# A two-layer cross-attention and expert kernel on one core: loads issued inside the norms, norms in four parts, query parts in eight buffers

## The chip, the cores and the metric

The kernel is one program on one core of a Trainium2 chip. The metric is device time in microseconds (us), the median over runs; lower is better. The engines are named as in the profile: PE (matrix), PEld (its weight loads), DVE (vector), ACT (scalar), POOL (GpSimd) and SP (which here only issues DMAs). "SPq", "ACTq" and "PEq" are the sequencers of these engines.

## The reference, cut to what matters

x is 16 batches of 256 tokens by 128 features, ctx_1024 is 16 batches of 1601 keys by 128 features. Two layers run one after the other on x:

```
layer 0:  x = x + cross_attention(layernorm(x), ctx_1024, mask)       # 16 heads of 8
          x = x + experts(layernorm(x))                               # 16 experts, top 4, plus bias rows
layer 1:  x = x + cross_attention(layernorm(x), [ctx_1024, x], mask)  # 2 heads of 64, normed q and k
          x = x + routed_experts(layernorm(x)) + shared_expert(...)   # 32 experts, top 1
```

## The kernel before, in words

The 4096 tokens lie as 32 tiles of 128 tokens in `x_sb`. The program is a row of stages. Each stage opens one `Block`, in which every engine has its own list of instructions; engines meet at a barrier where a block begins and ends, so nothing of a stage starts before all of the stage ahead is done, and that holds for SP as well. Within a block the engines wait for each other by semaphores. `Alloc.start_at_one` adds one to every semaphore of a stage before its block opens, on GpSimd, with a barrier behind it. Six stages call it: the first attention (42 semaphores), the first layer's experts (29), `l1_project` twice (36 each), `l1_other_blocks` (13) and `l1_shared` (6).

**Loads.** `start_loads` is a block of its own in which SP issues a list of DMAs; `await_loads` is a block in which SP waits for them. `load_tokens` loads x in the same way. Ahead of the norms `ln0`, `ln1` and `ln3` there are two, three and two such load blocks.

**`layer_norm`** works in two halves of 16 tiles. DVE takes the statistics of both halves; GpSimd takes the root of each half (a power of -0.5); then DVE norms the even and ACT the odd tiles; where the transposed result is wanted (`ln0`, `ln1`, `ln3`, not `ln2`), PE transposes groups of four tiles and ACT copies them out of PSUM, once it has normed all of its tiles.

**`l0_attention`** opens with a prologue. PE projects the queries in 8 chunks of 512 tokens (`project_queries`), ACT moves a chunk to `whole`, DVE splits it into three bfloat16 parts (`split_queries`, into one of two buffers `parts[:, g % 2]`), and ACT stores the parts to the DRAM tensor `q_parts` (`store_queries`, two DMAs a chunk, one for each batch). The keys of the first batch are projected and split in between. Then DVE clears its state (`alpha`, `m_diff`, `acc`, ..., `ps_o`) and says `state_ready`. PE and ACT wait for that and enter the loop of windows, one window a batch here, 16 in all: the branches of `each_window` are laid out for four key windows, of which one is live. In each window SP issues, once `half_free` and the stored keys allow, 8 DMAs for `k_st` (8 rows of 16 KB each) and 3 for `q_st` (24, 24 and 16 rows), which are the next batch's stacked operands, and then the load of the context after it. PE's first matmul of a window waits for both.

**`l0_router`** computes the 16 logits a token, picks four on DVE, and then adds the experts' bias rows in 8 groups of four tiles: PE transposes the weights into `r_ps_w`, ACT copies them to `wT`, PE multiplies `wT` by `b2` into `r_ps_b`, DVE adds that to x. There is one buffer of each.

## Time and profile before

| | us |
|---|---|
| median of 3 runs (2068.93 to 2070.52) | 2069.53 |
| the profiled execution, its own time | 2069.03 |
| its span | 2067.2 |
| PE busy in it | 1621.6 |
| DVE busy | 1061.9 |
| ACT busy | 864.9 |
| POOL busy | 322.6 |

The profiled execution is 0.5 us below the median, and its span 1.8 us below its own time. Busy times are sums over the whole span; the stages have different limits, so they say little about one stage.

### The profile page before, as it was taken

The page shows a single profiled execution, that of the slowest core. Times are in us where ns is not written, and L with a number is a line of the kernel's source. Part 1 is how long each engine was busy: PE and PEld are TensorE (multiplying, and loading weights), DVE is VectorE, ACT ScalarE, POOL GpSimd, SP SyncE. Part 2 cuts the span into 40 slices and gives each one's busy share as a digit, 9 for nine tenths or more (in the row PEclk, how much of TensorE's full clock was granted, in tenths as well). Part 3 has the DMA queues.
Part 4 walks back from the last instruction along what each step waited for, and adds up shares of the span by engine and source line. Part 5 has one row for each costly group of instructions (what it writes and reads, how often), then busy time and mean ns, then how long its engine had stood idle before and what let it go on. Part 6 is the DMA issues. An engine that isn't in the chain of part 4 may idle for free. (4 is left out here: it accounts for less than half of the span.)

```text
span 2067.2 us, 36846 instructions
## 1 busy us (share of the span) xinstructions
PE 1621.6 (78%) x10831; PEld 1056.7 (51%) x10929; DVE 1061.9 (51%) x3457; ACT 864.9 (42%) x1269; POOL 322.6 (16%) x552
## 2 busy tenths in 40 slices
PE   1429999998899997168999999997366999732697
PEld 1214444444444443156777777775354888631355
DVE  5436767676666664233444444343554656437233
ACT  2315555555555554203444444443343444320222
POOL 1022111111111111102001001000340000010535
PEclk9669999999999999558999999999567999956989
DMA  2224433433334320301110110110001111150232
GB/s 79 70 53 62 58 51 52 62 57 53 45 62 60 55 45 2 97 0 42 47 46 36 50 47 31 51 46 16 1 0 42 47 39 43 55 207 8 76 97 72
DMA packets 79797, 106.57 MB, mean 52 GB/s; under 512 B 12040, under 2 KB 61370, under 8 KB 77558
## 3 DMA queue, kind: packets, MB, share of 16 engines
q1 hardware_dynamic: 65526, 86.35, 19.6%
q10 hardware_dynamic: 11008, 11.54, 1.6%
q0 software_dynamic: 3072, 6.44, 0.9%
q8 instruction: 83, 1.36, 0.3%
q14 instruction: 108, 0.88, 0.2%
HBM read 71.39 MB, written 33.95 MB: 51 GB/s over the span
## 5 line engine op out<-in xcount | busy, mean ns | idle before, releaser
L940 DVE CUSTOM_DVE_ANT_0 masked<-ps_s,mask_bf 128x512 bf16<-128x512 f32 x512 | 344.9, 690 | 146.1 <-PE ps_s L617 90.6
L1454 DVE SCALAR_TENSOR_TENSOR x_sb<-e_ps_y,weight,x_sb 128x128 f32 x512 | 144.2, 344 | 282.8 <-PE e_ps_y L1272 282.8
L1272 PEld LDWEIGHTS e_ps_y<-w,e_hid 128*128 128x128 f32 x2048 | 248.2, 192 | 57.5 <-issue 34.5
L1272 PE MATMUL e_ps_y<-w,e_hid 128*128 128x128 f32 x2048 | 249.3, 275 | 0.0
L1372 ACT ACTIVATE e_hid<-e_ps_h,b 128x512 f32<-128x512 f32 x256 | 173.8, 687 | 166.2 <-PE e_ps_h L1259 159.7
L617 PE MATMUL ps_s<-k_st,q_st 128*128 128x512 bf16 x416 | 160.1, 385 | 88.0 <-issue 45.8
L1259 PE MATMUL e_ps_h<-xlnT,w 128*128 x448 | 210.8, 593 | 0.0
L641 PE MATMUL ps_p<-q_st,k_st 128*128 128x256 bf16 x1048 | 200.5, 273 | 0.0
L829 ACT ACTIVATE probsT<-ps_p 128x1024 f32<-128x1024 f32 x130 | 133.1, 1024 | 95.9 <-PE ps_p L641 95.1
L829 ACT ACTIVATE xln<-ps_p 128x1024 f32<-128x1024 f32 x132 | 135.1, 1024 | 81.9 <-PE ps_p L641 81.1
L641 PEld LDWEIGHTS ps_p<-q_st,k_st 128*128 128x128 bf16 x1048 | 102.8, 98 | 84.7 <-issue 0.7
L617 PEld LDWEIGHTS ps_s<-k_st,q_st 128*128 128x128 bf16 x512 | 49.9, 97 | 171.6 <-DVE m_win L940 94.3
L637 PE MATMUL ps_p<-maskT,ident_bf 128*128 128x512 bf16 x320 | 121.7, 380 | 3.5 <-issue 2.7
L1259 PEld LDWEIGHTS e_ps_h<-xlnT,w 128*128 128x128 f32 x448 | 76.5, 191 | 53.5 <-issue 53.5
L2025 DVE CUSTOM_DVE_ANT_0 b_scores<-b_ps_s,b_neg 128x768 f32<-128x768 f32 x64 | 61.1, 955 | 76.1 <-PE b_ps_s L1906 76.1
L823 ACT ACTIVATE q_st<-ps_p 3x1024 bf16<-3x1024 f32 x65 | 65.9, 1014 | 76.3 <-PE ps_p L628 76.2
L650 PE MATMUL ps_o<-probsT,v 128*9 128x256 f32 x1056 | 82.2, 383 | 5.2 <-DVE m_win L940 0.7
L650 PE MATMUL ps_o<-xln,v 128*9 128x256 f32 x1056 | 81.6, 381 | 4.7
L1905 PE MATMUL b_ps_s<-b_kT,qbd 128*128 128x512 f32 x128 | 67.0, 605 | 17.7 <-DMA b_kT<-kT_scratch 17.7
L214 PE MATMUL ln_pt<-ident,xln 128*128 128x128 f32 x64 | 14.8, 410 | 82.0 <-DVE xln L171 72.5
L637 PE MATMUL ps_p<-mask_kept,ident_bf 128*128 128x512 bf16 x204 | 78.3, 384 | 0.0
L552 POOL TENSOR_TENSOR a_passed<-a_zeros 128x1 f32<-128x1 f32 x64 | 12.3, 193 | 397.7 <-DVE neg_m L962 285.0
(334 smaller groups left out, 2640.0 us busy)
## 6 DMA issues: line engine op xcount, KB each, us to landing
k_st<-k_parts SPq DMA_DIRECT2D x128, 128.0 KB
sorted_x<-e_empty SPq DMA_DIRECT2D x16, 528.0 KB
xln<-sorted_x SPq DMA_DIRECT2D x24, 264.0 KB, 2.9
k_parts<-key_parts SPq DMA_DIRECT2D x16, 384.0 KB, 2.6
q_st<-q_parts SPq DMA_DIRECT2D x32, 192.0 KB
ctx_sb<-in_ctx SPq DMA_DIRECT2D x17, 256.0 KB
e_rows<-in_ctx SPq DMA_DIRECT2D x16, 256.0 KB, 3.1
v_scratch<-e_v_out ACTq DMA_DIRECT2D x16, 256.0 KB, 2.0
```

The source lines that it names most:

```text
L617: pe.matmul(ps_s[j % 2][:], q_st[:, half, h, t * P:(t + 1) * P], k_st[:, half, h, :], start=True, stop=True).then_inc(sem["s_ps"], 1)
L637: pe.matmul(bank, ident_bf[:], mask[:, k, :].unsqueeze(1).broadcast_to([P, 2, S]), start=True, stop=False)
L641: mm = pe.matmul(bank[:, c, :], k_st[:, half, h, k * P:(k + 1) * P], q_st[:, half, h, :], start=False, stop=(c == 1))
L650: mm = pe.matmul(ps_o[32 * i:32 * i + DV, quad % 2, :], v[:, half, k, h, :], probsT[quad % 2][:, k, i, :], start=(k == 0), stop=(k == KT - 1),
L823: act.activation(q_st[SHIFTED, half, 4 * quad:4 * quad + 4, :], ps_p[step % 2][SHIFTED].rearrange("p a (h q) -> p (a h) q", q=S), ACT.Copy ...
L829: act.activation(probsT[quad % 2][:, k].rearrange("p (a h) q -> p a (h q)", a=2), ps_p[step % 2][:], ACT.Exp, scale=SCALE0).then_inc(sem[" ...
L940: dve.tensor_tensor_reduce(masked[:, j % 2, :], ps_s[j % 2][:], mask_bf[:, j // 4, wi, :], 1.0, NO_MAX, ALU.add, ALU.max, m_win[:, c:c + 1 ...
L1259: mm = pe.matmul(ps_h[e % 2][:, half, :], w1[:, e, half * P:(half + 1) * P], xlnT[:, bass.ds(c * CH, CH)], start=True, stop=True)
L1272: mm = pe.matmul(ps_y[e % 2][:, t, :], hid[:, e % 2, half, t * P:(t + 1) * P], w2[:, e, half, :], start=(half == 0), stop=(half == 1))
L1372: act.activation(hid[:, e % 2, half, :], ps_h[e % 2][:, half, :], ACT.Gelu, bias=b1[:, e, half:half + 1]).then_inc(h_sb, 1)
L1454: dve.scalar_tensor_tensor(x_t, ps_y[e % 2][:, t, :], w_t, x_t, ALU.mult, ALU.add).then_inc(y_added, 1)
L1905: pe.matmul(ps_s[n % 2][:, 0:W], q, kT[:, half, :], start=True, stop=True)
```

## The change

1. `load_tokens` and `layer_norm` take a list of loads, which SP issues in their own block; `start_loads` and its blocks are gone. The weights and the mask of the first attention are issued right behind x. `await_loads` takes several semaphores in one block.
2. `layer_norm` has four parts of 8 tiles. DVE takes the statistics of part p and then finishes part p-1; in a group of four tiles DVE norms one and ACT three; ACT copies the transposed groups of part p-1 after it has normed part p. The loops are written out.
3. `start_at_one` deals the increments to four engines in turn.
4. First attention, prologue: `parts` has eight buffers, so DVE doesn't wait for a store; a chunk is stored with one DMA in rows of 1 KB; DVE clears its state ahead of the first chunk; GpSimd adds the bias row to x ahead of its memsets and without the wait for the last chunk.
5. First attention, window: SP waits for the one chunk that holds the batch, no longer for all; the `q_st` loads read pieces of 512 bytes out of the 1 KB rows.
6. The router has two buffers each of `r_ps_w`, `wT` and `r_ps_b`, and PE transposes group g before it multiplies group g-1.

```diff
     def start_at_one(self):
-        for sem in self.sems:
-            self.nc.gpsimd.sem_inc(sem, ONE)
+        engines = (self.nc.gpsimd, self.nc.vector, self.nc.scalar, self.nc.sync)
+        for i, sem in enumerate(self.sems):
+            engines[i % len(engines)].sem_inc(sem, ONE)
         self.nc.all_engine_barrier()
...
         def _(sp):
             sp.dma_start(x_sb[:], x.rearrange("b (t p) e -> p (b t) e", p=P)).then_inc(loaded, 16)
+            for arrived, pairs in loads:
+                for load_to, load_from in pairs:
+                    sp.dma_start(load_to, load_from).then_inc(arrived, 16)
             sp.wait_ge(loaded, 16)
...
-def layer_norm(nc, tag, src, dst, tiles, transposed=None, ident=None):
-    STEP = 8
-    PARTS = 2
+def layer_norm(nc, tag, src, dst, tiles, transposed=None, ident=None, loads=()):
+    PARTS = 4
     part = tiles // PARTS
...
+        @block.sync
+        def _(sp):
+            for loaded, pairs in loads:
+                for load_to, load_from in pairs:
+                    sp.dma_start(load_to, load_from).then_inc(loaded, 16)
...
+            for p in range(PARTS + 1):
+                if p < PARTS:
+                    for t in range(part * p, part * (p + 1)):
+                        dve.bn_stats(stats[:, t, :], src[:, t, :]).then_inc(counted, 1)
+                    dve.wait_ge(counted, part * (p + 1))
+                    for t in range(part * p, part * (p + 1)):
+                        dve.bn_aggr(mv[:, t, :], stats[:, t, :]).then_inc(merged, 1)
+                    dve.wait_ge(merged, part * (p + 1))
+                    dve.tensor_scalar(var[:, of(p)], mv[:, of(p), 1], EPS, None, ALU.add).then_inc(var_ready, 1)
+                if p:
+                    dve.wait_ge(root_ready, p)
+                    dve.scalar_tensor_tensor(shift[:, of(p - 1)], mv[:, of(p - 1), 0], -1.0, rstd[:, of(p - 1)], ALU.mult,
+                                             ALU.mult).then_inc(scaled, 1)
+                    dve.wait_ge(scaled, p)
+                    for g in groups(p - 1):
+                        dve.tensor_scalar(dst[:, 4 * g, :], src[:, 4 * g, :], rstd[:, 4 * g:4 * g + 1],
+                                          shift[:, 4 * g:4 * g + 1], ALU.mult, ALU.add).then_inc(normed, 1)
...
+            for p in range(PARTS + 1):
+                if p < PARTS:
+                    act.wait_ge(scaled, p + 1)
+                    for g in groups(p):
+                        for t in range(4 * g + 1, 4 * g + 4):
+                            act.activation(dst[:, t, :], src[:, t, :], ACT.Identity, bias=shift[:, t:t + 1],
+                                           scale=rstd[:, t:t + 1]).then_inc(normed_act, 1)
+                if p and transposed is not None:
+                    for g in groups(p - 1):
+                        act.wait_ge(turned, g + 1)
+                        act.activation(transposed[:, g * 4 * P:(g + 1) * 4 * P],
+                                       pt[g % 2][:].rearrange("p t q -> p (t q)"), ACT.Copy).then_inc(moved, 1)
...
-        parts = a.sb("parts", [P, 2, PARTS0, W], BF16)
+        parts = a.sb("parts", [P, NT * P // W, PARTS0, W], BF16)
...
-                for part in range(2):
-                    sp.wait_ge(sem[f"q_stored{part}"], ONE + CHUNKS // 2 * (W // S) * 16)
+                sp.wait_ge(sem[f"q_stored{c // QT % 4}"], ONE + (b // 8 + 1) * 16)
                 for g, group in enumerate(Q_GROUPS):
                     at_row = g * PARTS0 * D0
-                    sp.dma_start(q_st[at_row:at_row + len(group) * D0, half, :, :].rearrange("r h k -> r (h k)"),
-                                 q_parts[bass.ds(b, 1), 0:len(group)].rearrange(
-                                     "o c (d h) k -> (o c d) (h k)", h=H0)).then_inc(sem["q_stacked"], 16)
+                    sp.dma_start(q_st[at_row:at_row + len(group) * D0, half, :, :],
+                                 q_parts[bass.ds(b // 2, 1), 0:len(group), :, half * S:(half + 1) * S].rearrange(
+                                     "o c (d h) k -> (o c d) h k", h=H0)).then_inc(sem["q_stacked"], 16)
...
-            pool.wait_ge(sem["q_split"], ONE + CHUNKS)
...
             def store_queries(g):
                 act.wait_ge(sem["q_split"], ONE + g + 1)
-                for i in range(W // S):
-                    act.dma_start(q_parts[g * W // S + i].rearrange("c p k -> p c k"),
-                                  parts[:, g % 2, :, i * S:(i + 1) * S]).then_inc(sem[f"q_stored{g % 2}"], 16)
+                if g >= 4:
+                    act.wait_ge(sem[f"q_stored{g % 4}"], ONE + 16)
+                act.dma_start(q_parts[g].rearrange("c p k -> p c k"), parts[:, g, :, :]).then_inc(
+                    sem[f"q_stored{g % 4}"], 16)
...
             def split_queries(g):
                 dve.wait_ge(sem["q_sb"], ONE + g + 1)
-                if g >= 2:
-                    dve.wait_ge(sem[f"q_stored{g % 2}"], ONE + g // 2 * (W // S) * 16)
...
+            for state, value in ((alpha, 0.0), (m_diff, 0.0), (acc, 0.0), (m_all, NO_MAX), (m_new, NO_MAX), (neg_m, 0.0)):
+                s0.mark(dve.memset(state[:], value))
+            s0.settle()
+            dve.memset(ps_o[:], 0.0).then_inc(sem["state_ready"], 1)
             for g in range(CHUNKS):
                 split_queries(g)
...
+            for g in range(NT // 4 + 1):
+                if g < NT // 4:
+                    if g >= 2:
+                        pe.wait_ge(s_moved, g - 1)
+                    for i in range(4):
+                        mm = pe.transpose(ps_w[g % 2][0:E0, i, :], weight[:, 4 * g + i, :], ident[:])
+                    mm.then_inc(s_turn, 1)
+                if g:
+                    pe.wait_ge(s_moved, g)
+                    if g >= 3:
+                        pe.wait_ge(s_added, g - 2)
+                    for i in range(4):
+                        mm = pe.matmul(ps_b[(g - 1) % 2][:, i, :], wT[:, (g - 1) % 2, i, :], b2[:], start=True, stop=True)
+                    mm.then_inc(s_bias, 1)
...
+                load_tokens(nc, d["x"], x_sb, ident, q_st, k_st,
+                            [(weights_loaded, weight_loads), (mask_loaded, mask_loads)])
...
+                layer_norm(nc, "ln1", x_sb, xln, NT, xlnT, ident, [
+                    (router_loaded, router_loads), (experts_loaded, expert_loads), (small_loaded, small_loads)])
+            await_loads(nc, (router_loaded, len(router_loads)))
...
+            layer_norm(nc, "ln3", x_sb, sent[:, :, 0:E], NT, xlnT, ident, [(wgu_loaded, wgu_loads), (wd_loaded, wd_loads)])
```

Three places in the order of instructions. The first is SP between the first attention and the experts, before the change: three load blocks (each ends with a branch), whose DMAs are all issued before the norm's block begins.

```order
L406 UNCONDITIONAL_BRANCH
L224 UNCONDITIONAL_BRANCH
L229 DMA rb<-in_L_ffn_router_b 128x16
L231 DMA rw<-in_L_ffn_router_w 128x16
L231 DMA b<-in_L_ffn_b 16x128
L221 UNCONDITIONAL_BRANCH
L224 UNCONDITIONAL_BRANCH
L231 DMA w<-in_L_ffn_w 128x16x256
L231 DMA w<-in_L_ffn_w 128x32x128
L231 DMA b<-in_L_ffn_b 128x32x1
L221 UNCONDITIONAL_BRANCH
```

After the change the same DMAs follow one branch, the one into the norm's own block.

```order
L400 UNCONDITIONAL_BRANCH
L154 UNCONDITIONAL_BRANCH
L158 DMA rb<-in_L_ffn_router_b 128x16
L158 DMA rw<-in_L_ffn_router_w 128x16
L158 DMA b<-in_L_ffn_b 16x128
L158 DMA w<-in_L_ffn_w 128x16x256
L158 DMA w<-in_L_ffn_w 128x32x128
L158 DMA b<-in_L_ffn_b 128x32x1
L158 DMA a1ctx_gain<-in_L_xattn_ln_x_g 128x1
```

No DMA was added or taken away there; the blocks between them went. The second place is DVE in the prologue of the first attention, before: the last chunk's split, the clearing of the state, and the reading of the window flags.

```order
L902 CAST parts<-whole 128x512
L904 TENSOR_TENSOR rest<-whole,parts 128x512
L906 CAST parts<-rest 128x512
L908 TENSOR_TENSOR parts<-rest,parts 128x512
L927 MEMSET alpha 128x32
L927 MEMSET m_diff 128x32
L927 MEMSET acc 128x4896
L927 MEMSET m_all 128x544
L927 MEMSET m_new 128x32
L927 MEMSET neg_m 128x96
L929 MEMSET ps_o 128x512
L452 TENSOR_LOAD flags
```

After, the clearing stands ahead of the first chunk's split:

```order
L885 UNCONDITIONAL_BRANCH
L911 MEMSET alpha 128x32
L911 MEMSET m_diff 128x32
L911 MEMSET acc 128x4896
L911 MEMSET m_all 128x544
L911 MEMSET m_new 128x32
L911 MEMSET neg_m 128x96
L913 MEMSET ps_o 128x512
L892 CAST parts<-whole 128x512
L894 TENSOR_TENSOR rest<-whole,parts 128x512
```

Seven memsets moved from behind the eighth chunk to ahead of the first. The third place is PE in the router's last part, after the change, with buffer numbers; before it, transposes and multiplications took turns (`r_ps_w`, `r_ps_b`, `r_ps_w`, ...) on one buffer each.

```order
L1083 MATMUL r_ps_l<-rw,xlnT1 128x16 x32
L1091 MATMUL r_ps_w0<-ident,weight 16x128 x4
L1091 MATMUL r_ps_w1<-ident,weight 16x128 x4
L1098 MATMUL r_ps_b0<-b2,r_wT 128x128 x4
L1091 MATMUL r_ps_w0<-ident,weight 16x128 x4
L1098 MATMUL r_ps_b1<-b2,r_wT 128x128 x4
```

The transposes of a group now stand ahead of the multiplication of the group before it.

## Rows read from the trace of the kernel before

**Rows 1.** The page, part 1: busy us, share of the span, instructions.

```profile
PE 1621.6 (78%) x10831; PEld 1056.7 (51%) x10929; DVE 1061.9 (51%) x3457; ACT 864.9 (42%) x1269; POOL 322.6 (16%) x552
```

**Rows 2.** Timeline of the start: start, us, engine, line, operation, [idle before, releaser].

```profile
11.74 0.37 SPq L227 DMA_DIRECT2D a0bv<-in_L_xattn_bv  x1
...
16.59 1.94 DVE L153 BATCH_NORM_STATS2 ln_stats<-x_sb  x8 [7.10 <-PEq L221]
...
44.23 0.60 ACT L201 ACTIVATE xlnT<-ln_pt 128x512 f32<-128x512 f32 x1 [0.26 <-PE ln_pt L214]
```

**Rows 3.** Timeline, from the first attention's end to the router.

```profile
823.85 0.37 SPq L229 DMA_DIRECT2D rb<-in_L_ffn_router_b  x1
...
849.68 0.47 SPq L231 DMA_DIRECT2D live_mask<-in_mask_BxS_bk  x1
...
850.91 1.95 DVE L153 BATCH_NORM_STATS2 ln_stats<-x_sb  x8 [28.24 <-PEq L221]
...
856.59 2.92 POOL L184 TENSOR_TENSOR ln_rstd<-ln_var,ln_expo 128x16 f32<-128x16 f32 x1 [5.91 <-DVE ln_var L161]
...
862.48 6.26 ACT L192 ACTIVATE xln<-x_sb,ln_shift,ln_rstd  x16 [41.64 <-DVE ln_shift L165]
...
876.69 13.39 PE L1093 MATMUL r_ps_l<-rw,xlnT 128*128 128x16 f32 x64 [1.96 <-PEq L236]
```

**Rows 4.** Timeline around the last norm, `ln3`.

```profile
1801.86 0.39 SPq L231 DMA_DIRECT2D wgu<-in_L_ffn_routed_gate_w  x1
...
1810.67 10.37 SPq L231 DMA_DIRECT2D wd<-in_L_ffn_routed_down_w  x1
...
1847.85 11.92 PE L2147 MATMUL g_ps_l<-gate,xlnT 128*128 128x32 f32 x64 [1.57 <-PEq L53]
```

**Rows 5.** Timeline between the mask stage and the first attention.

```profile
61.98 0.16 DVE L353 CAST flags<-m_lasts 1x4 int32<-1x4 f32 x1
...
67.38 1.06 POOL L534 MEMSET v<- 128x1152 f32 x1 [36.00 <-POOLq L48]
```

**Rows 6.** Timeline of the attention's prologue and its first window.

```profile
96.18 3.13 SPq L514 DMA_DIRECT2D k_st<-k_parts  x8
...
113.73 0.43 DVE L902 CAST parts<-whole 128x512 bf16<-128x512 f32 x1 [13.24 <-DMA q_parts<-parts]
...
122.17 0.48 DVE L929 MEMSET ps_o<- 128x512 f32 x1 [0.18 <-DVE neg_m L927]
...
138.27 0.60 PE L617 MATMUL ps_s<-k_st,q_st 128*128 128x512 bf16 x1 [43.16 <-issue]
...
139.56 0.69 DVE L940 CUSTOM_DVE_ANT_0 masked<-ps_s,mask_bf 128x512 bf16<-128x512 f32 x1 [16.90 <-PE ps_s L617]
```

**Rows 7.** Timeline of one group of the router's bias loop.

```profile
905.38 0.59 ACT L1115 ACTIVATE r_wT<-r_ps_w 16x512 f32<-16x512 f32 x1 [9.35 <-PE r_ps_w L1100]
906.02 2.07 PE L1105 MATMUL r_ps_b<-b,r_wT 16*128 16x128 f32 x8 [0.68 <-ACT r_wT L1115]
```

**Rows 8.** Windows: stretch, us, busy by engine, granted clock, DMA share, GB/s.

```profile
874.00:875.40 1.40, 0.73 (x5) 0.42 (x4) 0.00 (x0) 1.19 (x2) 0.00 (x0) 1.00 0.00 0
904.30:934.80 30.50, 24.27 (x96) 17.24 (x96) 5.50 (x8) 4.69 (x8) 0.00 (x0) 0.50 0.00 1
```

**Rows 9.** Timeline of the attention's second and third windows.

```profile
180.83 0.39 PE L617 MATMUL ps_s<-k_st,q_st 128*128 128x512 bf16 x1 [1.05 <-DMA q_st<-q_parts]
...
197.20 3.02 SPq L514 DMA_DIRECT2D k_st<-k_parts  x8
...
221.65 0.38 PE L617 MATMUL ps_s<-k_st,q_st 128*128 128x512 bf16 x1
```

**Rows 10.** DMA queue 1 in 206 to 211, 216.3 to 219 and 219.3 to 220.6 us: packets, MB, share.

```profile
q1 hardware_dynamic: 168, 0.33, 66.9%
q1 hardware_dynamic: 74, 0.27, 44.9%
q1 hardware_dynamic: 183, 0.09, 41.8%
```

181 lines of the change are left out of this document (58 added, 123 removed).

## The prediction

> **What bounds the kernel now.** No engine bounds it as a whole: PE, the busiest, works 78% of the span [rows 1]. I read the windows by stage first, to find stretches in which every engine stands still, then the timeline of each such stretch, for what is first and last in it. Stages are walled off by barriers, so time taken off the path of one stage comes off the total in full; what matters is which chain ends last in each stage. The reader is to see five kinds of lost time. (1) Load blocks: from 823.85 to 850.9 us SP issues its loads and DVE waits 28.24 us for its first statistics [rows 3]; the same from 1801.86 to 1821.0 ahead of the last norm [rows 4], and from 11.74 to 16.59 at the start [rows 2]. (2) The norms themselves: DVE starts at 16.59 and the last transposed copy ends at 44.83, 28.2 us [rows 2]; the second starts at 850.91 and the router follows at 876.69 [rows 3]. (3) The gaps in which GpSimd raises semaphores: 5.2 us from DVE's last mask operation to GpSimd's first memset [rows 5]. (4) The attention's prologue: DVE waits 13.24 us for a store of query parts, then clears its state until 122.65, and PE enters the first window only at 138.27 [rows 6]. (5) The router's bias loop, 30.5 us at half the clock (1.2 GHz), with PE 80% busy [rows 8].
>
> **The change part by part.**
>
> *Load block at the start.* The loads go out while x is on its way. The norm's block, which began at about 16.2, begins where the first load was issued, 11.74: **4.5 us** gained. The work that hides them is x's own transfer; issued behind it they reach neither DVE nor the turning of the weights 20 us later.
>
> *A norm in four parts.* Statistics of 16 tiles take 5.5 us (850.91 to the power's start at 856.59, less the semaphore), so 8 take 2.8; GpSimd's power takes 2.92 for 16 columns, at most that for 8 [rows 3]. ACT norms a tile in 6.26/16 = 0.39 us [rows 3] and copies a group in about 0.6 [rows 2]. With t = 0 at DVE's start: DVE has done the statistics of parts 0 and 1 at 5.7, the first part's scale at 6.0 (its root has been there), then one part every 3.7 us: scales at 6.0, 9.8, 13.5 and, after the last root, 16.5. ACT needs 2.35 us for its six tiles a part and 1.2 for two copies: tiles 6.2 to 8.6 and 9.8 to 12.2, two copies, tiles 13.6 to 16.0, two copies, tiles 17.2 to 19.6, four copies, of which the last waits some 0.5 for PE: 21.7 to 22. I take **21.7 us**. ACT is the one that ends last; it takes 24 tiles of 32 instead of 16, which is why the four parts bring less than they could. `ln0`: 28.2 - 21.7 = **6.5 us** gained. `ln2` has no copies; there it was DVE's statistics (2 x 5.5 us), a root and 6.3 us of tiles, and is now ACT's fourth part, 19.6: about **0.5 us** lost.
>
> *Loads inside `ln1`.* The block now ends with the later of the norm (0.4 + 21.7) and SP's issues: 849.68 + 0.47 - 823.85 = 26.3, less 0.8 for two block changes that go. SP ends last, at 849.35. From there to the router as from the norm's end before (about 1.3): 850.7 instead of 876.69 [rows 3], **26.0 us** gained. The norm is hidden under SP's issues entirely; had the norm stayed as it was, it would still be (24.5).
>
> *Loads inside `ln3`.* SP issues until 1821.0 [rows 4], 19.2 us, and the norm needs 22.1: the norm ends last. 1801.9 + 0.35 + 21.7 + 1.3 = 1825.3 instead of 1847.85: **22.5 us** gained. The weights' transfer is under way beside the norm; half of it already was.
>
> *Semaphores on four engines.* 162 increments in six stages; 121 leave GpSimd's line. The gap of 5.4 us less about 1.3 for a change of blocks, over 42, is 0.1 each [rows 5]; the gap also holds the clearing of the stage before, so I take 0.08: **9.5 us**. Bounds: 0.05 and 0.1, 6 to 12 us.
>
> *Prologue of the attention.* DVE no longer waits 13.24 us and 0.75 in two short waits behind that, and the clearing (from the last split's end, 116.03, to 122.17 + 0.48 = 122.65, 6.6 us) runs while DVE has nothing to do. It leaves the prologue at 122.65 - 20.6 = 102.1. Behind that lie the reading of the flags and the branches past three dead windows: 139.56 - 122.65 = 16.9 on DVE, 15.6 on PE [rows 6]. DVE would be ready at 119.0, PE (whose last wait is then the eighth chunk, near 99) at 115. The data: `k_st` issues start at 96.18 [rows 6] and in a window the whole stack takes from 197.20 to 219.3 [rows 9, 10], 22.1 us, so 118.3. DVE ends last, the data 0.7 behind it. From 139.56 to 119.0 would be 20.6; since the branches' code now comes through DMA queues that are full, where they were empty, I take **18.5 us**, bounds 14 and 20.6. GpSimd's 9 us of bias moves to the front; PE and ACT want its third memset only at the values of the first batch, over 10 us later, so it is free. If that cover were gone it would cost a few us once.
>
> *`q_st` in pieces of 512 bytes.* The same 64 rows are now 1024 packets. At the tail, 216.3 to 219, 44.9% of 16 engines for 2.7 us are 19.4 us of work for 32 packets of 8 KB (and a few small ones): 0.57 us each, 36 ns per 512 bytes [rows 10]. Right behind come the context's 175 packets of 512 bytes: 41.8% of 20.8 us, 50 ns each. In 206 to 211, beside `k_st` (which keeps eight engines, 40 us of the 53.5), 128 such packets took 105 ns each [rows 10]. So the tail grows from 2.6 us to 3.6 at 50 ns (bounds: no growth at 36 ns; 7.5 us, 4.9 more, at 105 ns). I take 50 ns, since the packets that end last run after `k_st` is through, as the context's do. What is the slack? One window in fifteen waited for `q_st`, 1.05 us [rows 9]; the third began at 221.65, 2.3 us after the data. I take 1 us as the mean, so a delay of 1 us costs only where slack is short: **2 us** lost over 15 windows; upper bound (4.9 - 1) x 15 = 59 us.
>
> [...]
>
> *Router.* A group takes PE 1.0 for the transposes and 2.0 for the products, and 0.68 is waiting for ACT [rows 7]. Two buffers take the waiting away: at 1.2 GHz 8 x 3.0 + 1.5 = 25.5 instead of 30.5, 5 us gained. Now PE has no pause in the loop. After five us of transposes back to back in `ln1` the granted clock stood at 1.00 [rows 8], 2.4 GHz; in this loop, with pauses, it never rose in 30 us. If it rises after some 4.5 us, the other 6.5 groups take 1.6 us each: 4.5 + 10.4 + 1.5 = 16.4, **14.0 us** gained. I take this.
>
> [...]
>
> *Sum.* 4.5 + 6.5 + 26.0 + 22.5 + 9.5 + 18.5 + 14.0 = 101.5; less 0.5 and 2.0 = 99.0. The profiled execution took 2069.0; 2069.0 - 99.0 = 1970.0, and the median lay 0.5 above it: **1970.5 us**, say 1970.
>
> **The rivals.**
> - *Router stays at 1.2 GHz.* For it: 30 us at 0.50 with PE 80% busy [rows 8]. 9 us less gain: 1979.
> - *The windows wait for `q_st`.* The packets' price is that of the crowded stretch in part, say 75 ns: 2.7 us more tail, 1.7 beyond the slack, 25 us in 15 windows: 1993. For it: the stack ends close to the next window in every window. Against: the tail runs alone.
> - *The entry stays where it was*: the data or the branches, not DVE, set the first window; with the bounds of 14 us and of 6 for the semaphores, 1978; if it also meets the slow router, 1987.
> - *Slower than before.* By one mechanism only: the 512-byte packets, each at more than (99/15 + 1 + 2.6) x 7.2 / 512 = 0.14 us on the 7.2 engines busy at the tail. At 0.16 us a window would wait 7.8 us: 15 x 7.8 = 117, less the 101 gained: 2086. The dearest row shows 105 ns, so this is remote.
> - *No change* would need the same price to fall just at 0.14 us.
>
> **How the numbers follow.** Forecast 0.47 (1960 to 1976), slow router 0.23, entry 0.1, windows 0.16, slower 0.03, no change 0.01. The range for 8 in 10 reaches from 1956 (norm and entry at their better bounds) to 1992, which takes in the slow router and most of the waiting windows. From no change a measurement of this kernel tells 0.2%, 4 us. Faster 0.96, same 0.01, slower 0.03.
>
> **What would show it.** In the new profile: first statistics at about 12 us; `ln0`, `ln3` near 22 us, `ln1`'s block ended by SP; router about 26 us after the attention's end, its loop near 16 us with the clock at 1.00; the first window's first masked reduction some 33 us earlier than 139.56 (4.5 + 6.5 + 3.5 + 18.5); no DVE wait on `q_parts`; waits of PE for `q_st` in few windows, of 1 us. Windows longer than 41 us would prove me wrong on the packets; an SP that takes longer than 26 us over its issues, because the norm's engines now compete with it, on `ln1`.

## The result, and the profile after

| | us |
|---|---|
| before, median of the 4 runs beside it | 2070.03 |
| changed, median of 4 runs (1976.26 to 1980.86) | 1978.21 |
| the profiled execution of the changed kernel, its own time | 1976.26 |
| its span | 1974.6 |
| predicted | 1970 (1956 to 1992) |

The ratio of the times is 0.9557, with a 95% interval of 0.954 to 0.9574. The kernel became 92 us faster; 99 were forecast. First the new page's first part:

```profile
PE 1620.2 (82%) x10831; PEld 1055.6 (53%) x10929; DVE 1050.6 (53%) x3441; ACT 875.0 (44%) x1300; POOL 326.2 (17%) x560
```

The busy times are nearly those of [rows 1]: 1620 us of PE in both. The change took out waiting, not work. Stage by stage, from the first instruction of one stage to the first of the next, in the two profiled executions:

| stretch | before | after | gain | forecast |
|---|---|---|---|---|
| start to DVE's first statistics | 16.59 | 12.11 | 4.5 | 4.5 |
| `ln0` and the turning of the weights | 32.79 | 25.71 | 7.1 | 6.5 |
| six gaps with semaphores | 5.2, 4.5, 4.0, 4.0, 2.2, 2.0 | 2.8, 2.3, 2.0, 2.0, 1.5, 1.8 | 9.4 | 9.5 |
| first attention, GpSimd's first row to PE's first window | 70.89 | 56.93 | 14.0 | 18.5 |
| its 16 windows, to SP's first load | 685.58 | 681.88 | 3.7 | -2.0 |
| loads and `ln1`, to the router | 52.84 | 27.89 | 24.9 | 26.0 |
| router: logits | 13.43 | 13.84 | -0.4 | 0 |
| router: bias loop | 30.40 | 24.04 | 6.4 | 14.0 |
| `ln2` with the gap ahead of it | 21.54 | 20.94 | 0.6 | -0.5 |
| loads and `ln3`, to the route | 45.99 | 21.56 | 24.4 | 22.5 |
| route: the gate's logits | 11.95 | 13.87 | -1.9 | 0 |
| all the rest | | | 0.0 | 0 |

A gap is counted from the last operation of one stage to the first of the next. The gains sum to 92.6, the difference of the spans. The profiled execution was the quickest of four, 2 us below the median. Where PE enters and where DVE enters move apart, so the line between the entry and the windows is partly one of counting: together they gained 17.7 us, and 16.5 were forecast. Now the places. The timeline of the changed kernel's start (start, us, engine, line, operation, and idle before with its releaser):

```profile
12.11 1.65 DVE L165 BATCH_NORM_STATS2 ln_stats<-x_sb 128x6 f32<-128x128 f32 x8 [2.61 <-PEq L54]
...
14.79 1.67 POOL L187 TENSOR_TENSOR ln_rstd<-ln_var,ln_expo 128x8 f32<-128x8 f32 x1 [2.62 <-DVE ln_var L170]
...
31.86 0.60 ACT L201 ACTIVATE xlnT<-ln_pt 128x512 f32<-128x512 f32 x1 [0.26 <-PE ln_pt L216]
```

Against [rows 2] the norm begins 4.5 us earlier and takes 20.35 us (12.11 to 31.86 + 0.60) instead of 28.2. I had said 21.7. The first scale stands 4.9 us behind DVE's start, not 6.0, for two reasons: DVE's statistics of 8 tiles take 2.4 us, not 2.8, and GpSimd's power takes 1.67 us for 8 columns, where I had priced it at the 2.92 of 16. From there to the last copy it is 15.4 us, where 15.7 were forecast. Behind `ln0` the turning of the weights took 0.8 us longer than before, which I can't explain; so the stretch gained 7.1 and the norm alone 7.9. The same stretch at `ln1`:

```profile
792.23 0.36 SPq L158 DMA_DIRECT2D rb<-in_L_ffn_router_b  x1
792.28 1.64 DVE L165 BATCH_NORM_STATS2 ln_stats<-x_sb 128x6 f32<-128x128 f32 x8 [1.24 <-PEq L54]
...
795.66 9.72 SPq L158 DMA_DIRECT2D b<-in_L_ffn_b  x1
...
805.42 4.59 SPq L158 DMA_DIRECT2D a1ctx_gain<-in_L_xattn_ln_x_g  x1
...
812.02 0.60 ACT L201 ACTIVATE xlnT<-ln_pt 128x512 f32<-128x512 f32 x1 [0.26 <-PE ln_pt L216]
...
817.95 0.47 SPq L158 DMA_DIRECT2D live_mask<-in_mask_BxS_bk  x1
820.08 13.73 PEld L1083 LDWEIGHTS r_ps_l<-rw,xlnT 128*128 128x128 f32 x64 [8.50 <-issue]
```

The norm is through at 812.6, SP with its issues at 818.4, and the router follows SP, as forecast. Two of SP's rows, 9.72 and 4.59 us, are over half of its 26.2 us. In `ln3` the two end together:

```profile
1730.50 0.38 SPq L158 DMA_DIRECT2D wgu<-in_L_ffn_routed_gate_w  x1
...
1739.47 10.62 SPq L158 DMA_DIRECT2D wd<-in_L_ffn_routed_down_w  x1
...
1750.30 0.60 ACT L201 ACTIVATE xlnT<-ln_pt 128x512 f32<-128x512 f32 x1 [0.26 <-PE ln_pt L216]
...
1752.06 13.84 PE L2141 MATMUL g_ps_l<-gate,xlnT 128*128 128x32 f32 x64 [1.79 <-PEq L54]
```

SP's last issue ends at 1750.09, ACT's last copy at 1750.90. And the gate's logits, the same 64 products, take 13.84 us where [rows 4] have 11.92. The entry of the first attention:

```profile
82.75 2.90 SPq L508 DMA_DIRECT2D k_st<-k_parts  x8
...
86.97 0.69 DVE L898 TENSOR_TENSOR parts<-rest,parts 128x512 bf16<-128x512 f32 x1
...
110.35 0.61 PE L609 MATMUL ps_s<-k_st,q_st 128*128 128x512 bf16 x1 [29.92 <-issue]
...
114.01 0.69 DVE L930 CUSTOM_DVE_ANT_0 masked<-ps_s,mask_bf 128x512 bf16<-128x512 f32 x1 [26.34 <-PE ps_s L609]
```

DVE's last split ends at 87.66, and its first masked reduction comes 26.3 us later; in [rows 6] it was 16.9 behind its last operation. It comes 25.6 us earlier than the 139.56 of before, where 33 were forecast. PE idles 29.9 us, all of it put down to nothing the profile shows. Last, two rows of the bias loop, and the loop's windows row (stretch, us, busy of PE, PEld, DVE, ACT and POOL with instructions, granted clock, DMA share, GB/s):

```profile
852.90 2.07 PE L1098 MATMUL r_ps_b<-b,r_wT 16*128 16x128 f32 x8
...
854.90 1.02 PE L1091 MATMUL r_ps_w<-ident,weight 128*16 128x128 f32 x4
848.00:872.20 24.20, 23.30 (x96) 17.32 (x96) 5.59 (x9) 4.70 (x8) 0.00 (x0) 0.50 0.00 1
```

PE has no pause any more (23.30 of 24.20 us busy, where [rows 8] have 24.27 of 30.50), and the granted clock is still 0.50. The loop fell 7.6 us short of its forecast. That this is nearly the whole of the 8 us between forecast and result is chance: the entry fell short by 4.5, the gate by 1.9 and `ln1` by 1.1, and the windows (5.7), `ln3` (1.9), `ln2` (1.1) and `ln0` (0.6) brought more than forecast.

### The profile page after: what moved, and what is told of

The parts are those of the page before. It is cut to its first block and busy times, and to the rows that moved or that the text cites. A ratio compares the mean times of both kernels' runs of the same rounds, so it can differ in the third digit from the quotient of the medians.

```text
span 1974.6 us, 36124 instructions
## 1 busy us (share of the span) xinstructions
PE 1620.2 (82%) x10831; PEld 1055.6 (53%) x10929; DVE 1050.6 (53%) x3441; ACT 875.0 (44%) x1300; POOL 326.2 (17%) x560
## 5 line engine op out<-in xcount | busy, mean ns | idle before, releaser
L1266 PEld LDWEIGHTS e_ps_y<-w,e_hid 128*128 128x128 f32 x2048 | 248.2, 192 | 57.7 <-issue 34.7
L1899 PE MATMUL b_ps_s<-b_kT,qbd 128*128 128x512 f32 x128 | 67.0, 606 | 17.3 <-DMA b_kT<-kT_scratch 17.3
L1928 PE MATMUL b_ps_o<-b_v,xln 128*128 128x64 f32 x512 | 66.8, 273 | 0.0
```

The costliest lines, as they stand in the source:

```text
L1266: mm = pe.matmul(ps_y[e % 2][:, t, :], hid[:, e % 2, half, t * P:(t + 1) * P], w2[:, e, half, :], start=(half == 0), stop=(half == 1))
L1899: pe.matmul(ps_s[n % 2][:, 0:W], q, kT[:, half, :], start=True, stop=True)
L1928: mm = pe.matmul(ps_o[:, half, t, h, :], probsT[:, f, :], value, start=(k == 0), stop=(k == TILES1 - 1))
```

## The experiments

Each is the changed kernel with one thing altered. The expectations stood before the runs. Each group of four or fewer ran on one chip beside runs of the kernel before, whose medians were 2068.9 to 2069.5. Times are medians of 4 or 5 runs, or a single one where I say so. A part of each difference is the entry of the attention, which an edit elsewhere moves too: in the changed kernel and the nine variants with the same rows, loads and clearing, the second window began 97.5 to 101.0 us behind GpSimd's first row. So small differences are read from the stage.

### The router as before (u_router)

```diff
-        ps_w = [a.ps(f"r_ps_w{i}", [P, 4, P]) for i in range(2)]
-        ps_b = [a.ps(f"r_ps_b{i}", [P, 4, P]) for i in range(2)]
+        ps_w = a.ps("r_ps_w", [P, 4, P])
+        ps_b = a.ps("r_ps_b", [P, 4, P])
...
+            for g in range(NT // 4):
+                pe.wait_ge(s_moved, g)
+                for i in range(4):
+                    mm = pe.transpose(ps_w[0:E0, i, :], weight[:, 4 * g + i, :], ident[:])
```

> The changed kernel with the router of before (one buffer each of r_ps_w, wT and r_ps_b, transposes and products in turn). Theory A (the two buffers took away PE's 0.68 us of waiting a group and no more; the granted clock stays 0.50 either way): the bias loop takes 30.5 us instead of 24.0, the kernel 1978 + 6.4 = 1984.6. Rival: the 6 us came from something else in the stage, and the loop takes 24 us here too: 1978.

1982.05 us (ratio to before 0.9587, 0.9564 to 0.9609). The loop took 30.40 us, to 0.01 the time of before, against 24.04. The kernel's median rose by 3.8 us only, as its entry came earlier (1.6 us on PE). Theory A holds for the loop: two buffers are worth 6.4 us there and leave the clock where it was.

### All increments on GpSimd (u_sems)

```diff
-        engines = (self.nc.gpsimd, self.nc.vector, self.nc.scalar, self.nc.sync)
+        engines = (self.nc.gpsimd,)
```

> The changed kernel with all of start_at_one's increments on GpSimd. Theory A (0.08 us for each of 121 increments on GpSimd): the gaps ahead of the first attention, the experts, the two projections grow by 2.4, 2.2, 1.9 and 2.6 us, the kernel by 9.5, to 1987.7. Rival: the gaps are the price of barriers and of the clearing of the stage before; then each grows by less than 1 us and the kernel by less than 4.

1988.91 us (1981.48 to 1997.97; ratio 0.9613, 0.9573 to 0.9654). The gaps grew by 2.6, 1.9, 1.9 and 2.3 us, and two smaller ones by 0.7 and 0.5: 9.9 us for 121 increments, 0.08 each. Theory A holds, at the price that it took; the small rival is out. The runs of this kernel lie 16 us apart, so its median says less than the gaps.

### The norm in halves, loads inside (u_norm)

```diff
-    PARTS = 4
+    STEP = 8
+    PARTS = 2
```

With them come back the order, the division of tiles and the copies of before.

> The changed kernel with the norm of before (halves), loads still issued in its block. Theory A: the first norm takes 28.2 us instead of 20.4 (+7.8); the second stays under SP's 26.2 us of issues or passes it by 1 to 2 (0 to +2); ln2 -0.4 or better; the last takes 26 instead of 20.4 (+5.4), but its transposes stand close together at its end, the granted clock is up when the gate's 64 products begin, and these take 11.9 us instead of 13.8 (-1.9), the router's 13.4 instead of 13.8 (-0.4). Sum +10.5 to +12.5: about 1989. Rival: the gate's products are slow in the changed kernel because of the weights still on their way, not because of the norm's order; then they take 13.8 here too and the sum is +13 to +15.

1994.33 us (1993.32 to 1995.61; ratio 0.9636, 0.9618 to 0.9655), 16 us slower than the changed kernel, 4 to 5 more than expected. By stage: `ln0` +7.3 (27.67 against 20.35), `ln1`'s block +1.2, `ln3` to the route +5.2, gate -1.3. These are the expected ones. Another 9 us came where the norm has no part, in the 16 windows (691.07 against 681.88), of which 3 are PE entering them that much earlier, counted from GpSimd's first row; I come back to that below. The gate's clock, the question of this run, in its windows (first three rows) and in the changed kernel's (last row):

```profile
1772.00:1774.00 2.00, 0.42 (x4) 0.45 (x5) 0.00 (x0) 0.94 (x2) 0.43 (x4) 1.00 1.04 384
1774.00:1776.00 2.00, 2.00 (x16) 2.00 (x15) 0.00 (x0) 0.82 (x1) 0.52 (x3) 0.75 1.04 382
1776.00:1778.00 2.00, 2.00 (x11) 2.00 (x11) 0.00 (x0) 0.00 (x0) 0.00 (x0) 0.50 1.03 372
...
1752.00:1754.00 2.00, 1.94 (x10) 1.97 (x10) 0.00 (x0) 1.28 (x1) 0.96 (x6) 0.50 1.09 387
```

With the norm in halves PE ends it with 24 transposes back to back, the clock stands at 1.00 when the gate's products begin at 1773.58, and falls within the first 2.4 us of them; they take 12.5 us. With four parts the transposes come in eights with pauses of 1.3 us, the clock is at 0.50 from the first product, and they take 13.9. The DMA share is above 1 in both, so the rival (weights on their way) is out. Four parts thus cost 1.3 to 1.9 us in the stage behind them, which I had not priced. At the router no such difference appeared (13.84 in both): there PE stands still behind the norm while SP issues, in u_norm for 4.5 us, in which the clock went from 1.00 (830.4 to 832) to 0.50 (from 834.9).

### Query parts in 8 KB rows (u_rows)

```diff
-                act.dma_start(q_parts[g].rearrange("c p k -> p c k"), parts[:, g, :, :]).then_inc(
+                for i in range(W // S):
+                    act.dma_start(q_parts[g * W // S + i].rearrange("c p k -> p c k"),
+                                  parts[:, g, :, i * S:(i + 1) * S]).then_inc(sem[f"q_stored{g % 4}"], 16)
```

> The changed kernel with the query parts stored batch by batch (two DMAs a chunk) and read back in 8 KB rows; eight buffers and the early wait stay. Theory A (PE bounds the windows, the data end before the next one either way): 1978 within 2 us, no window longer than 41.4 us by more than 1, at most one wait for q_st of about 1 us. Rival 1 (my prediction: 512-byte pieces cost the windows 2 us): 1976. Rival 2 (the 512-byte pieces are what made the windows 3.7 us shorter in sum): 1982.

1979.91 us (ratio 0.9569, 0.9548 to 0.959), the same as the changed kernel's. The fourth to the eighth window take 41.2 to 41.5 us here, in the changed kernel and in the kernel before alike. PE waited for `q_st` once in this kernel, 1.3 us, never in the windows of the changed one, and once, 1.0 us, in u_norm, which has the 512-byte pieces. So for the later windows theory A holds, and my term of 2 us is not there. The entry is another matter, and I had not asked about it: PE entered 3.4 us later than in the changed kernel, and the second window began 103.6 us behind GpSimd's first row, later than in any of the ten kernels with the small pieces (97.5 to 101.0). This run changes the pieces and the number of stores together, so which of the two helps the entry stays open.

### The clearing behind the splits (u_clear)

```diff
+            for g in range(CHUNKS):
+                split_queries(g)
...
             s0.settle()
             dve.memset(ps_o[:], 0.0).then_inc(sem["state_ready"], 1)
-            for g in range(CHUNKS):
-                split_queries(g)
```

> The changed kernel with DVE's clearing of its state back behind the eighth chunk's split. Theory A (the code behind the branches is fetched slowly while k_st's rows of 16 KB are on their way, and quickly once they are through): the clearing falls into the time of that transfer, and the first masked reduction comes 1 to 3 us later than in the changed kernel (114.0): the kernel 1979 to 1981. Rival (DVE's 26.3 us from its last split to the first window are a fixed price of the branches): 6.6 us later, 1984.8.

1981.6 us (ratio 0.9569, 0.9546 to 0.9592). DVE cleared from 87.69 to 94.3, and its first masked reduction came at 114.52, 0.5 us later than in the changed kernel; but PE entered at 113.71, 3.4 later, and so the second window began 3.6 later. Behind GpSimd's first row the ten kernels that clear early and have the same rows and loads had their first masked reduction after 57.4 to 61.3 us and their second window after 97.5 to 101.0; this one has 61.4 and 103.6. So moving the 6.6 us of clearing is worth 0 to 4 us by the first figure and 3 to 6 by the second. The kernel became 3.4 us slower, a little above theory A's range and below the rival's 6.6; the medians' intervals overlap, and the full 6.6 is unlikely rather than excluded. Theory A's slow fetch beside `k_st` is counted in packets in the next experiment.

### Thin key loads (t_thin)

```diff
-                    sp.dma_start(k_st[slot * D0:(slot + 1) * D0, half, :, :].rearrange("d h k -> d (h k)"),
-                                 k_parts[pick[1]].rearrange("(d h) k -> d (h k)", h=H0)).then_inc(sem["k_stacked"], 16)
+                    sp.dma_start(k_st[slot * D0:(slot + 1) * D0, half, 0, :],
+                                 k_parts[pick[1]].rearrange("(d h) k -> d h k", h=H0)[:, 0, :]).then_inc(sem["k_stacked"], 16)
```

> The changed kernel, but each of the eight k_st DMAs of a window brings only the first of 16 heads (1/16 of the bytes); the other heads keep stale operands, so part of the computation is left out; number and order of DMAs and all waits stay. Theory A (instruction fetch beside k_st's data is what makes the entry long): DVE's wait from its last split to the first masked reduction falls from 26.3 us to about the 16.9 of before, so the first window comes at 104 to 106 instead of 114.0. Rival (the branches themselves take that long when DVE comes early, since code comes after something else): unchanged, 113 to 115. Later windows stay at 41.4 us by both, as PE bounds them.

One run, 1972.73 us. The timeline of the entry:

```profile
86.70 0.69 DVE L898 TENSOR_TENSOR parts<-rest,parts 128x512 bf16<-128x512 f32 x1
...
100.00 0.60 PE L609 MATMUL ps_s<-k_st,q_st 128*128 128x512 bf16 x1 [19.82 <-issue]
...
106.28 0.69 DVE L930 CUSTOM_DVE_ANT_0 masked<-ps_s,mask_bf 128x512 bf16<-128x512 f32 x1 [18.89 <-issue]
```

DVE's 26.3 us became 18.9, PE's 29.9 became 19.8; the first window's reduction came at 106.3, a little above the 104 to 106 of theory A and far from the rival's 113 to 115. What filled the difference is the transfer of `k_st`, with the stores of query parts beside it, which ended at 91.5 here and at 103.3 in the changed kernel. The page's DMA part lists two queues of the kind instruction, 8 and 14, whose packets I take for the code (packets, MB, share). Of the kernel before from 122.6 to 138.2, of the changed kernel from 87.7 to 100.4 (k_st under way), and from 100.4 to 110.3 (k_st through):

```profile
q14 instruction: 14, 0.11, 3.6%
q8 instruction: 5, 0.08, 3.3%
...
q8 instruction: 2, 0.03, 1.3%
q14 instruction: 3, 0.02, 0.7%
...
q8 instruction: 4, 0.07, 4.1%
q14 instruction: 7, 0.06, 3.7%
```

In the changed kernel 5 packets of code came in the 12.7 us beside `k_st`, with the DMA engines 75% busy, and 11 in the 9.9 us behind it, at 31%. In the kernel before 19 came in 15.6 us at 18%, and in t_thin 10 in the 12.5 us from 87.5 to 100. Theory A holds, by one run. The data were not what ended last in the changed kernel: the query rows and the context were through at 106.5, 3.9 us ahead of PE's first product (in u_rows and u_clear 8.1 and 8.5 us ahead). But t_thin moves data and code together, so how much of PE's 10 us is either stays open.

### PE kept busy ahead of the bias loop (t_warm)

```diff
             mm.then_inc(s_logit, 1)
+            for i in range(14):
+                pe.matmul(ps_b[i % 2][:].rearrange("p t q -> p (t q)"), ident[:], xlnT[:, (i % 8) * W:(i % 8 + 1) * W],
+                          start=True, stop=True)
```

> The changed kernel with 14 extra products of 128x128 by 512 on PE (into r_ps_b, overwritten later) right behind the router's logits, in the 14 us in which PE waits for DVE. Theory A (the bias loop's own work does not hold the clock up): the granted clock rises in the extra products and falls again in the first part of the loop, which takes 20 to 23 us instead of 24.0. Rival (the clock, once up, stays up as PE has no pause): the loop takes 12 to 14 us.

One run, 1971.83 us, 6.4 below the changed kernel. The loop took 20.83 us, which explains 3.2 of them. Windows rows, in the same columns as above, first of the extra products (833.2 to 848), then of the loop:

```profile
836.00:838.00 2.00, 2.00 (x4) 0.93 (x3) 1.97 (x12) 0.00 (x0) 0.00 (x0) 0.50 0.00 0
838.00:840.00 2.00, 2.00 (x4) 0.72 (x3) 1.89 (x6) 0.63 (x1) 0.00 (x0) 0.75 0.00 0
840.00:842.00 2.00, 2.00 (x6) 0.95 (x5) 1.93 (x6) 0.00 (x0) 0.00 (x0) 1.00 0.00 0
...
850.00:852.00 2.00, 2.00 (x18) 1.62 (x16) 0.69 (x1) 0.59 (x1) 0.00 (x0) 1.00 0.03 8
852.00:854.00 2.00, 2.00 (x13) 1.62 (x12) 0.69 (x1) 0.59 (x1) 0.00 (x0) 0.67 0.00 0
854.00:856.00 2.00, 2.00 (x9) 1.20 (x9) 0.69 (x1) 0.24 (x1) 0.00 (x0) 0.50 0.00 0
```

The clock rose under products of 128x128 by 512 and fell again in the loop, 4.5 us behind its begin, while PE was busy 2.00 of 2.00 us. A group takes 1.6 us at 1.00 and 2.95 at 0.50. So what my forecast took for the loop at a clock of 1.00 (1.6 a group) was right, and that this loop would get or keep that clock was wrong. Theory A holds.

### Another bias loop, by four tiles (b_bias)

```diff
-                    for i in range(4):
-                        mm = pe.transpose(ps_w[g % 2][0:E0, i, :], weight[:, 4 * g + i, :], ident[:])
+                    pe.transpose(ps_w[g % 2][0:R, :], weight[:, 4 * g:4 * g + 4, :].rearrange("p t e -> p (t e)"),
+                                 ident[:]).then_inc(s_turn, 1)
...
+                    pe.matmul(ps_b[(g - 1) % 2][:].rearrange("p t q -> p (t q)"), wT[:, (g - 1) % 2, :],
+                              b2_wide[:].rearrange("p t q -> p (t q)"), start=True, stop=True).then_inc(s_bias, 1)
```

> The changed kernel with another bias loop: one transpose turns the weights of four tiles (128x64) at once, and one product over 64 rows with b2 laid out four times on the diagonal of a 64x512 tile gives the bias of four tiles. Theory A (the loop was long because each of its 96 small operations paid its own price at 1.2 GHz): a group takes 0.3 + 0.94 us at 1.2 GHz, the loop about 11.5 us instead of 24.0, the kernel 1966. If the clock rises in it, 8 us and 1962. Rival (the loop waits in turn for ACT and DVE, 0.4 and 0.7 us a group with their semaphores): a group stays at 2 us or more, loop 17 us, 1971.

1970.42 us (ratio 0.9519, 0.9497 to 0.9542), 8 us below the changed kernel; the loop took 19.4 us, not 11.5, and neither theory named that. The loop explains 4.6 of the 8; in the profile the last stage is 2.9 us shorter too, as in t_warm, and nothing in either edit accounts for that. One row of the loop, and its windows row:

```profile
851.39 2.07 PE L1101 MATMUL r_ps_b<-r_b_wide,r_wT 64*128 64x512 f32 x2
...
858.00:861.00 3.00, 3.00 (x6) 0.95 (x6) 1.13 (x2) 0.36 (x2) 0.00 (x0) 0.50 0.00 0
```

The profile shows the one product of a group as two instructions (x2) of 1.06 us each, 2.07 us together with a little overlap, where I had counted 0.94 for the product; PE, not ACT or DVE, still sets the pace (in the loop DVE waits 14.0 us for it, and its weight loads wait 0.6 us for ACT). With one transpose and one product of 512 columns over 64 rows a group, PE is busy in 3.00 of the 3.00 us of the windows row and in 18.49 of the 18.70 us from 848.3 to 867, and the clock is 0.50 in both. No extra products ran ahead of this loop, so whether it would have kept a clock of 1.00 is not tested.

### The experts' weights last (b_loads)

```diff
-                    (router_loaded, router_loads), (experts_loaded, expert_loads), (small_loaded, small_loads)])
+                    (router_loaded, router_loads), (small_loaded, small_loads), (experts_loaded, expert_loads)])
```

> The changed kernel with another order of the loads in ln1: router's, then b1 and the small ones, the experts' 2 x 2 MB last. Theory A (b1's 9.7 and the next load's 4.6 us of issue are SP waiting for room behind the 4 MB, not their own price): SP is through with its issues in 10 to 15 us, the norm ends last (20.4 us), the block ends 5.8 us earlier: 1972.4. Rival (b1's 4096 pieces of 4 bytes cost their 9.7 us of issue wherever they stand): SP still takes 26 us, 1978.

1972.8 us (ratio 0.9528, 0.9498 to 0.9558), as theory A had it. SP's last rows and the router's first:

```profile
802.99 0.42 SPq L158 DMA_DIRECT2D b<-in_L_ffn_b  x1
803.46 5.02 SPq L158 DMA_DIRECT2D w<-in_L_ffn_w  x2
...
814.93 1.43 PE L1083 MATMUL r_ps_l<-rw,xlnT 128*128 128x16 f32 x6 [2.42 <-PEq L229]
```

The load of `b` costs 0.42 us of issue where it stands ahead of the 4 MB, and cost 9.72 behind them. SP needs 15.7 us instead of 26.2, the norm ends last, and the router starts 22.2 us behind the block's begin instead of 27.9.

### Another division of the norm (b_norm)

```diff
+    on_dve = lambda g: 1 if g < n_groups // 2 else 2
+    by_dve = lambda g: g >= n_groups // 2 and g % 2 == 0
...
-            pt = [a.ps(f"{tag}_pt{i}", [P, 4, P]) for i in range(2)]
+            pt = [a.ps(f"{tag}_pt{i}", [P, 4, P]) for i in range(PTS)]
```

> The changed kernel with another division of the norm: in its last two parts DVE norms two tiles of four instead of one, DVE copies two of the last four transposed groups, four buffers in PSUM instead of two. Theory A (ACT ends last and everything behind its last scale is its queue): the first and last norms take 17.3 instead of 20.4 us, ln2 1.6 less, ln1 stays under SP's issues: 1978 - 3.1 - 3.1 - 1.6 = 1970.5. Rival (PE's transposes at 1.2 GHz, 0.25 us each, end last): 1 us a norm, 1975.5.

1974.47 us (ratio 0.9536, 0.9507 to 0.9565), where 1970.5 was expected. The norm takes 17.52 us, as said (17.3). But in `ln3` it is no longer what ends the block:

```profile
1739.31 10.62 SPq L164 DMA_DIRECT2D wd<-in_L_ffn_routed_down_w  x1
...
1747.03 0.60 ACT L217 ACTIVATE xlnT<-ln_pt 128x512 f32<-128x512 f32 x1 [0.82 <-PE ln_pt L234]
...
1751.08 4.24 PE L2159 MATMUL g_ps_l<-gate,xlnT 128*128 128x32 f32 x19 [4.08 <-PEq L54]
```

SP's issue ends at 1749.93, ACT's copy at 1747.63: of the 2.8 us, 0.5 reach the gate. `ln2`, at which 1.6 were expected, gave 0.4: its own work is 3.3 us shorter and the gap ahead of it 2.9 longer. That gap is longer in t_warm and b_bias as well, and I can't explain it.

### The three together (c_all)

The last three diffs in one kernel.

> The three together: bias loop by four tiles, loads in the other order, norm divided otherwise. Theory A (they lie in different stages or on different engines; with the loads in the other order the norm sets ln1's block too, so its 3.1 us count there as well): 12.5 + 5.8 + 7.8 + 3.1 = 29 us less, 1949. Rival (the three parts don't add, since the router's start is set by the loads' transfer): 20 us less, 1958.

1957.98 us (1957.26 to 1958.74; ratio 0.9459, 0.9434 to 0.9483). That is the rival's number, but not for its reason: SP is through with its issues at 802.50, the norm's last copy ends at 804.69 and the router starts at 806.11, behind the norm. The three do add, at their measured sizes: 7.8, 5.4 and 3.7 us by the medians, and 3.2 more in `ln1`, where the shorter norm counts only with the loads reordered. That makes 20.1, and 20.2 were measured. Begin of the block to the router 18.98 us instead of 27.89 (-8.9), start to the mask -3.6, bias loop -4.6, `ln2` -0.4, `ln3` -0.9.

### The three, all 128 rows, and the last load later (c_best)

```diff
+            for i in range(12):
+                pe.matmul(ps_b[i % 4][:].rearrange("p t q -> p (t q)"), ident[:], xlnT[:, (i % 8) * W:(i % 8 + 1) * W],
+                          start=True, stop=True)
...
+                    pe.transpose(ps_w[e8 % 2][:], weight[:, 8 * e8:8 * e8 + 8, :].rearrange("p t e -> p (t e)"),
+                                 ident[:]).then_inc(s_turn, 1)
...
+                        pe.matmul(ps_b[g % 4][:].rearrange("p t q -> p (t q)"), wT[:, (e8 - 1) % 2, :],
+                                  b2_wide[:, h].rearrange("p t q -> p (t q)"), start=True, stop=True).then_inc(s_bias, 1)
...
-            layer_norm(nc, "ln3", x_sb, sent[:, :, 0:E], NT, xlnT, ident, [(wgu_loaded, wgu_loads), (wd_loaded, wd_loads)])
+            layer_norm(nc, "ln3", x_sb, sent[:, :, 0:E], NT, xlnT, ident, [(wgu_loaded, wgu_loads)])
```

> The three together, and two things that the runs before this one suggested. (1) The bias loop by eight tiles: one transpose of 128x128 weights, then two products over all 128 rows (b2 eight times on the diagonal of a 128x1024 tile), with 12 extra products of 128x128 by 512 on PE behind the router's logits. (2) The last 4 MB (wd) issued in the route's block, not in ln3's, where SP's issues (19.1 us) had become what ends the block. Theory A (the granted clock rises over products that take all 128 rows and stays, and neither over 64 rows nor over 16): the loop takes 8 x 0.86 + 4 x 0.3 + 1.5 = 9.6 us instead of 19.4, ln3 to gate 18.7 instead of 20.2: 1958 - 9.8 - 1.5 = 1946.7. Rival (the loop's clock falls back whatever the rows): 8 x 1.71 + 4 x 0.5 + 1.5 = 17 us, 1954.

1947.89 us (1944.92 to 1949.51; ratio 0.9413, 0.9393 to 0.9432): 122 us below the kernel before, 30 below the changed one. A row of the loop, and its windows row:

```profile
839.29 1.88 PE L1124 MATMUL r_ps_b<-r_b_wide,r_wT 128*128 128x512 f32 x4
...
836.60:846.00 9.40, 7.80 (x20) 3.29 (x20) 5.52 (x9) 1.00 (x4) 0.00 (x0) 1.00 0.00 0
```

Over all 128 rows the granted clock stays at 1.00, though PE is busy only 7.80 of 9.40 us, and the loop takes 8.8 us (9.6 expected). The 12 extra products had raised the clock ahead of it; the loop without them was not run. `ln3`'s block to the gate took 18.6 us (18.7 expected).

## Why the prediction was right, and where it was not

**Load blocks and norms.** Right in mechanism and nearly in size. `ln1` is bounded by SP's issues, `ln3` by the norm, as the text had it. Two sizes were off: the first scale came 1.1 us earlier than priced (DVE's statistics took 2.4 us a part, priced at 2.8, and GpSimd's power for 8 columns 1.67, priced at 2.92 for want of a row), which made each norm 1.4 us shorter; SP's 26.2 us did not shrink by the block changes. I took these 26 us as given and did not ask why one load of 16 KB costs 9.72: that is its place behind 4 MB of loads, and in b_loads, ahead of them, it costs 0.42.

**Semaphores.** 9.4 in the two profiles and 9.9 in u_sems, beside the 9.5 forecast: right in mechanism and size.

**The entry of the attention.** The step "since the branches' code now comes through DMA queues that are full, where they were empty, I take 18.5 us, bounds 14 and 20.6" was an estimate, and no row stood beside it. The runs show what it names: with the DMA engines 18% busy, 19 packets of the instruction queues came in 15.6 us in the kernel before (122.6 to 138.2); with them 75% busy, 5 came in 12.7 us in the changed one (87.7 to 100.4). They also show that it was priced too low: 14.0 us of gain came on PE, 11.6 on DVE. DVE left the prologue as early as I had said (34.2 us behind GpSimd's first row, 34.7 forecast), but then needed 26.3 us to the first window, not 16.9 and some 2. t_thin shows that 7.5 us of these 26.3, and 10.1 of PE's 29.9, go with `k_st`'s transfer; u_clear shows that with this wait in place not all of the 6.6 us of clearing comes back. I had added the terms of DVE's line (13.24 + 0.75 + 6.6) as if each came off in full; behind that line the wait for the first window grew from 16.9 to 26.3 us and took a part back.

**The windows.** I priced the smaller rows at 2 us lost. Nothing was lost: the windows of the changed kernel show no wait for `q_st`, and u_rows, with rows of 8 KB, has the same later windows. My sign against myself, windows longer than 41 us, was badly set, as they took 41.2 to 41.5 before the change too. The 3.7 us that the windows gained came to me by luck; no term named them. By SP's issues of `k_st` the windows stand 41.1 to 41.6 us apart in the kernels that I compared, but for the first two and the ninth, at which the loop of eight windows starts over; the ninth's distance to the one before is 45.1 us before, 44.1 in the changed kernel, 47.0 in u_norm and 46.8 in u_sems. Of the 9 us that u_norm lost there 3.0 are PE's earlier entry, 2.9 the ninth and 2.3 the first two. The code of the windows is the same in these kernels. No run shows a cause, and it stays open.

**The router.** This is the step that failed: "If it rises after some 4.5 us, the other 6.5 groups take 1.6 us each", and "I take this". The loop did lose its pauses and gained 6.4 us, but pauses were not what kept the clock down. The rise after some 4.5 us of the loop, on which the 14.0 us stood, is in no run: the clock was 0.50 over all 24.2 us. In u_router and in the changed kernel it is 0.50, with pauses and without; in t_warm it rises over products of 128 rows by 512 columns and falls in this very loop; over 64 rows (b_bias) it does not rise; in c_best it stays up over 128 rows, once raised, and there with pauses. But the rows alone do not tell the two levels apart. The router's own logits are 64 products over all 128 rows with 16 columns each; here are their windows rows in the changed kernel, in the kernel before and in c_best:

```profile
820.20:833.80 13.60, 13.60 (x64) 13.60 (x64) 0.00 (x0) 0.00 (x0) 0.00 (x0) 0.50 0.01 2
...
876.70:890.00 13.30, 13.30 (x64) 13.27 (x64) 0.00 (x0) 0.00 (x0) 0.00 (x0) 0.52 0.01 1
...
812.00:822.40 10.40, 10.40 (x50) 10.40 (x50) 0.00 (x0) 0.00 (x0) 0.00 (x0) 0.50 0.65 180
```

PE was busy throughout, and the clock was 0.50; in the kernel before and in c_best it had been 1.00 as they began and fell within 2 us. The kernel before thus already held a row against my step: a clock of 1.00 up to 877 us, and 0.50 from 878 us on, with PE busy all through the logits. The rival "router stays at 1.2 GHz" gave 1979, with 0.23; the measured median is 1978.2. Its mechanism came true, its number by luck as well: it left the loop 5.0 us of gain and the loop had 6.4, and what the entry lost the windows brought. By 1.2 and 2.4 GHz my forecast means a granted clock of 0.50 and 1.00. The traces give no frequency; they show a product of 512 bfloat16 columns starting every 0.43 us at 0.50, from 110.75 us on in the changed kernel, and every 0.22 us at 1.00, from 221.65 us on in the kernel before. That is 1.2 and 2.4 columns a ns. That PE would get the faster clock once it had no pause was my estimate; these runs show that a busy PE alone is not enough: it was busy 23.3 of 24.2 us at 0.50 in the loop and 13.6 of 13.6 in the logits.

**What was left out.** The clock again: a norm whose last transposes come with pauses hands PE at a clock of 0.50 to the gate's logits, 1.9 us against the kernel before, of which u_norm gives back 1.3.

## What to carry to other kernels

Before you count on a faster clock, look for rows in which the same kind of operation ran at it: here the granted clock was 0.50, with PE busy nearly throughout, in the loops of products over 16 rows (23.3 of 24.2 us) and over 64 rows (18.5 of 18.7), and in products over 128 rows with 16 columns (13.6 of 13.6). Laying four small operands on the diagonal of one with 64 rows cut the loop from 24.0 to 19.4 us; laying eight on one with 128 rows, behind extra products that had raised the clock, cut it to 8.8. A DMA's time of issue can be that of the loads ahead of it (9.72 us behind 4 MB, 0.42 ahead of them): put the large ones last in an engine's list, and when work has been hidden under issues, look which of the two ends last now. When a stall is taken away ahead of branches, the next bound can be the fetch of the code behind them, which was slower here beside large transfers (5 packets in 12.7 us beside `k_st`, 11 in 9.9 us behind it; DVE's wait of 26.3 us became 18.9 when `k_st` shrank).

## What the hardware showed that I had not expected

- The granted clock while PE was busy, or nearly: 0.50 over 16 rows (23.3 of 24.2 us), over 64 rows by 512 columns (18.5 of 18.7 us) and over 128 rows by 16 columns (13.6 us); from 0.50 to 1.00 some 6 us into products over 128 rows by 512 columns, and back to 0.50 when the 16-row loop followed (t_warm).
- Packets of the two instruction queues: 5 in 12.7 us beside `k_st`'s rows of 16 KB, 11 in 9.9 us behind them.
- The issue of one load of 16 KB in pieces of 4 bytes: 0.42 us ahead of 4 MB of loads, 9.72 behind them.
- GpSimd's power: 2.92 us for 16 columns, 1.67 for 8.
